# Twelve attention and feed-forward blocks on one core: Gelu and layer norm in another order, and the sums of squares copied out of PSUM

**Profile.** The page is one execution under the profiler, slowest core; times in us unless marked ns, Lnnn a source line. Parts: engine busy times, 40 slices in busy tenths (PEclk is TensorE's granted clock), DMA queues, the critical chain, the costliest instruction groups (busy, mean ns, idle before and its releaser), DMA issues.

```text
span 4310.0 us, 166378 instructions
## 1 busy us (share of the span) xinstructions
PE 3833.7 (89%) x68960; PEld 2473.8 (57%) x68960; DVE 2919.5 (68%) x4180; ACT 2893.3 (67%) x4772; POOL 2562.2 (59%) x1898
## 2 busy tenths in 40 slices
PE   4889976999999999999999999899999999999997
PEld 1344424666666666666666666666666666666664
DVE  4666634776777767676776777676777767676774
ACT  3566644767677767767676777667677777777674
POOL 2222106766677666776666776666766667766662
PEclk6799957999999999999999999999999999999998
DMA  0000004555555555555555555555555555555553
GB/s 28 2 3 3 3 20 127 162 145 150 142 166 151 150 143 143 157 153 157 143 149 145 157 151 150 148 140 155 158 150 145 144 145 158 160 148 149 143 148 97
DMA packets 329819, 548.37 MB, mean 127 GB/s; under 512 B 50000, under 2 KB 260560, under 8 KB 319440
## 3 DMA queue, kind: packets, MB, share of 16 engines
q1 hardware_dynamic: 329040, 537.34, 44.1%
HBM read 21.50 MB, written 4.19 MB: 6 GB/s over the span
## 4 chain that ended last, share of the span: by engine, by line
PE 61%; ACT 9%; DVE 9%; issue 4%; DMA 0%; POOL 0%; SPq 0%; DVEq 0%; ACTq 0%; POOLq 0%
PE s_psum L1353 8%; PE ow_psum L1406 6%; PE ov_psum L1383 6%; PE ov_psum L1331 5%; PE t_psum L1394 5%; PE t_psum L1365 4%; PE s_psum L1435 3%; PE t_psum L1318 3%; PE qk_psum L1463 3%; PE qk_psum L1296 2%; PE qk_psum L1298 2%; PE qk_psum L1297 2%; PE qk_psum L1452 2%; PE s_psum L1348 2%; PE t_psum L1320 2%
## 5 line engine op out<-in xcount | busy, mean ns | idle before, releaser
L1092 POOL TENSOR_TENSOR swapped<-swapped,rope 128x512 f32<-128x512 f32 x768 | 1116.7, 1474 | 1098.0 <-DMA swapped<-xn 1094.9
L1181 ACT ACTIVATE v_in<-t_psum 128x512 f32<-128x512 f32 x384 | 230.1, 599 | 592.1 <-PE t_psum L1320 591.0
L1548 DVE SCALAR_TENSOR_TENSOR qk_t<-norms,z 128x1024 f32<-128x1024 f32 x384 | 604.1, 1573 | 23.3 <-DMA norms<-rnx 20.9
L1098 POOL TENSOR_TENSOR z<-z,swapped 128x512 f32<-128x512 f32 x384 | 601.9, 1568 | 0.0
L1555 DVE TENSOR_REDUCE mx<-s_psum 128x8 f32<-128x512 f32 x384 | 265.2, 691 | 443.7 <-PE s_psum L1353 443.3
L1533 DVE TENSOR_TENSOR z<-qk_psum,rope 128x1024 f32<-128x1024 f32 x384 | 467.3, 1217 | 139.4 <-ACT xn L1146 138.8
L1100 POOL TENSOR_TENSOR z<-z,swapped 128x512 f32<-128x512 f32 x384 | 544.7, 1419 | 0.0
L1406 PE MATMUL ow_psum<-oT,w_o 128*128 128x512 f32 x768 | 425.3, 637 | 0.8 <-ACT oT L1176 0.8
L1146 ACT ACTIVATE xn<-qk_psum 128x1024 f32<-128x1024 f32 x384 | 390.3, 1016 | 47.9 <-PE qk_psum L1298 45.7
L1383 PEld LDWEIGHTS ov_psum<-v_sh,pT 64*32 64x32 f32 x12288 | 324.0, 107 | 158.8 <-issue 158.8
L1353 PE MATMUL s_psum<-qk_t 64*32 64x64 f32 x24576 | 390.6, 220 | 27.2 <-issue 27.2
(11 more groups left out here) (161 smaller groups left out, 8303.0 us busy)
## 6 DMA issues: line engine op xcount, KB each, us to landing
swapped<-xn SPq DMA_DIRECT2D x768, 256.0 KB
norms<-rnx SPq DMA_DIRECT2D x1536, 128.0 KB
v_sh<-v_in SPq DMA_DIRECT2D x96, 780.0 KB, 5.8
v_sh<-v_in SPq DMA_DIRECT2D x96, 195.0 KB, 5.8
stage<-in_w_qkv SPq DMA_DIRECT2D x72, 128.0 KB, 2.6
ln_x<-xres SPq DMA_DIRECT2D x48, 128.0 KB
ln_x<-xres SPq DMA_DIRECT2D x48, 127.8 KB
w_o<-in_w_o SPq DMA_DIRECT2D x12, 256.0 KB, 3.7
```

The source lines that it names most:

```text
L1092: pool.tensor_tensor(x, x, rope[:, q, 1, :], ALU.mult).then_inc(other_ready, 1)
L1098: pool.tensor_tensor(z[:, k, 0, :], z[:, k, 0, :], swapped[:, k, 0, :], ALU.add).then_inc(z_ready, 1)
L1548: dve.scalar_tensor_tensor(qk_t[:, k, :, WIN:WIN + S], rnb[:, k, :, :], RN_CLAMP, z[:, k, :, :], ALU.max, ALU.mult).then_inc(qk_ready, 1)
```

**Old kernel.**

| what | value |
|---|---|
| median of 3 runs | 4310.32 us (4291.52 to 4318.14) |
| the profiled execution's own time, its span | 4311.79 us, 4310.0 us |
| mean granted TensorE clock | 0.934 of full speed |
| busy: PE, DVE, ACT, POOL | 89%, 68%, 67%, 59% of the span |
| chain that ended last, by engine | PE 61%, ACT 9%, DVE 9%, issue 4% |
| one gate product on the chain (four matmuls, s_psum L1435) | 0.86 us |
| wait of ACT norms L1156 for ov_psum in the slot before Gelu | 0.69 us |

**Reference program.**

```python
x = x + attn_ref(layernorm(x), ...)
x = x + ffn_ref(layernorm(x), ...)

def ffn_ref(x, ...):                     # 16 heads of 64, windows of 32
    for i in range(6):
        x = attn_layer(shift_tokens(x), Wqkv[i], q_scale[i], k_scale[i], Wo[i]) + x
        x = ffn_layer(shift_tokens(x), ln_g[i], ln_b[i], W1[i], b1[i], W2[i], b2[i]) + x

def attn_layer(x, Wqkv, qs, ksc, Wo):
    q, k, v = split_heads(x @ Wqkv)
    q = l2norm(q) * qs
    k = l2norm(k) * ksc
    q = q * cos * scale + rotate_half(q) * sin * scale
    k = k * cos / scale + rotate_half(k) * sin / scale
    return local_attention(q, k, v) @ Wo

def ffn_layer(x, g, bln, W1, b1, W2, b2):
    mu = x.mean(-1, keepdims=True)
    var = ((x - mu) ** 2).mean(-1, keepdims=True)
    xn = (x - mu) / sqrt(var + 1e-05) * g + bln
    a, gate = split(xn @ W1 + b1)        # 341 columns each
    return a * gelu(gate) @ W2 + b2
```

**Change tried.** The Gelu of a batch, with its two table loads, moves one slot on and from the end of a slot to a place behind the copy of pT, ahead of the logarithm of the sums; the three Gelus become one over all three tiles, and the oT copy goes between the first load and the Gelu. The gate, up and down products of the feed-forward block move by one slot too, and the first up product goes to the banks of qk_psum with the others. In the layer norm, ScalarE's logarithm and exponential go ahead of the v_in copy and the square of the root behind it; the product of the centred rows with the root goes to GpSimd, and the gain and the shift are one ScalarE operation. VectorE copies the sums of squares out of PSUM in every slot (`keep_squares`); the logarithm and the Newton step read the copy, and TensorE's next values wait for the copy and no longer for the Newton step.

```diff
-        sq = xn[:, 4:6, :]
+        sq = ln_std[:, :, :]
...
-        gel = (xn[:, 6, :], xn[:, 7, :], ln_std[:, 0, :])
+        gel = xn[:, 4:7, :]
+        ss = xn[:, 7, 0:256]
...
+                def normalise_rows(f):
+                    pool.wait_ge(fr_ready, f + 1)
+                    pool.wait_ge(fsq_ready, f + 1)
+                    alone(pool)
+                    pool.tensor_tensor(f_c, f_c, f_v, ALU.mult).then_inc(fn_ready, 1)
...
+                    b = span.batch(s, 3)
+                    if b is not None:
+                        normalise_rows(l * B + b)
...
                 def root_of(l, n, part_of):
                     if part_of == 0:
-                        act.wait_ge(ss_done, l * U + n + 1)
-                        act.activation(log_ss.rearrange("p (k t) -> p k t", k=2), ss_psum, ACT.Ln,
-                                       scale=ROOT_SCALE * ROOT_SCALE).then_inc(log_ready, 1)
+                        act.wait_ge(ss_read, l * U + n + 1)
+                        act.activation(log_ss, ss, ACT.Ln, scale=ROOT_SCALE * ROOT_SCALE).then_inc(log_ready, 1)
...
                 def root_of_variance(f):
                     act.wait_ge(fv_ready, f + 1)
-                    act.activation(f_sq, f_v, ACT.Ln).then_inc(flog_ready, 1)
+                    act.activation(f_sq, f_v, ACT.Ln, scale=4.0).then_inc(flog_ready, 1)
                     act.wait_ge(flog_ready, f + 1)
                     act.activation(f_root, f_sq, ACT.Exp, scale=-0.5).then_inc(froot_ready, 1)
+
+                def square_of_root(f):
                     act.wait_ge(froot_ready, f + 1)
-                    act.activation(f_sq, f_root, ACT.Square).then_inc(frsq_ready, 1)
-
-                def shift_scale(l, b):
+                    act.activation(f_sq, f_root, ACT.Square, scale=2.0).then_inc(frsq_ready, 1)
+
+                def scale_shift(l, b):
                     f = l * B + b
                     act.wait_ge(fn_ready, f + 1)
                     act.wait_ge(gain_in, (layer_of(l, b) + 1) * 16)
                     alone(act)
-                    act.activation(f_xn, f_c, ACT.Identity, bias=vec[:, 1:2], scale=-0.5).then_inc(xn_ready, 1)
+                    act.activation(f_xn, f_c, ACT.Identity, bias=vec[:, 1:2], scale=vec[:, 0:1]).then_inc(xn_ready, 1)
 
                 def keep_gate(l, b, c):
                     f, m = l * B + b, FC[c]
@@ -1214,54 +1226,58 @@
                         since(act, down_done, f)
                         act.wait_ge(w2_in, (layer_of(l, b) + 1) * FFN_IN)
                         alone(act)
-                    act.activation(halves(gel[c])[0:m, :, :], spare[0:m, :, :], ACT.Identity,
+                    act.activation(halves(gel[:, c, :])[0:m, :, :], spare[0:m, :, :], ACT.Identity,
                                    bias=vec[0:m, 6 + c:7 + c]).then_inc(gate_read, 1)
 
                 def gates(f):
                     act.wait_ge(gate_read, f * 3 + 3)
-                    for c in range(3):
-                        m = FC[c]
-                        act.activation(gel[c][0:m, :], gel[c][0:m, :], ACT.Gelu).then_inc(gel_ready, 1)
-                    act.preload_act_table_set("natural_log_exp_and_others")
+                    act.activation(flat(gel), flat(gel), ACT.Gelu).then_inc(gel_ready, 1)
 
                 high_part(0, 0)
                 copy_values(0, 0)
 
                 def slot(l, s, span):
+                    burst = span.batch(s, 8)
                     if span.live(s - 3):
                         exponentials(l, s - 3)
                     if span.live(s):
                         keep_raw(l, s)
                         squares(l, s)
                     for c in range(3):
-                        b = span.batch(s, 4 + c)
+                        b = span.batch(s, 5 + c)
                         if b is not None:
                             keep_gate(l, b, c)
                     if span.live(s - 3):
                         copy_pt(l, s - 3)
+                    if burst is not None:
+                        act.preload_act_table_set("gelu_and_others")
+                        if span.live(s - 4):
+                            copy_ot(l, s - 4)
+                        gates(l * B + burst)
+                        act.preload_act_table_set("natural_log_exp_and_others")
                     if span.live(s):
                         root_of(l, s, 0)
                         root_of(l, s, 1)
-                    if span.live(s - 4):
+                    if span.live(s - 4) and burst is None:
                         copy_ot(l, s - 4)
                     if span.live(s):
                         root_of(l, s, 2)
                     if s % PAIRS == 1 and span.live(s) and span.live(s + 7):
                         high_part(l, s // PAIRS + 1)
-                    if span.live(s + 1):
-                        copy_values(l, s + 1)
                     b = span.batch(s, 1)
                     if b is not None:
                         center_squares(l * B + b)
                     b = span.batch(s, 2)
                     if b is not None:
                         root_of_variance(l * B + b)
-                    b = span.batch(s, 3)
+                    b = span.batch(s, 4)
                     if b is not None:
-                        shift_scale(l, b)
-                    b = span.batch(s, 6)
+                        scale_shift(l, b)
+                    if span.live(s + 1):
+                        copy_values(l, s + 1)
+                    b = span.batch(s, 2)
                     if b is not None:
-                        gates(l * B + b)
+                        square_of_root(l * B + b)
...
-                        since(pe, rnx_ready, n)
+                        since(pe, ss_read, n)
...
                     if span.live(n + 3):
-                        pe.wait_ge(rnx_ready, l * U + n + 4)
+                        pe.wait_ge(ss_read, l * U + n + 4)
...
-                def first_up(l, b, s, span):
-                    pe.wait_ge(gate_read, (l * B + b) * 3 + 3)
-                    pe.wait_ge(sub_ready, span.count(l, s - 3))
+                def up(l, b, chunks, s, span):
+                    f = l * B + b
+                    pe.wait_ge(own_ready, span.count(l, s))
+                    since(pe, hid_ready if chunks[0] else ffn_done, f * 3 + 2 if chunks[0] else f)
                     alone(pe)
-                    for h in range(2):
-                        ins = nc.tensor.matmul(spare[:, h, :], w_1[:, 0:FC[0]], halves(f_xn)[:, h, :], start=True, stop=True)
-                    ins.then_inc(up_done, 1)
-
-                def later_up(l, b, c, s, span):
-                    pe.wait_ge(own_ready, span.count(l, s))
-                    if c == 2:
-                        pe.wait_ge(hid_ready, (l * B + b) * 3 + 2)
-                    alone(pe)
-                    nc.tensor.matmul(qk_psum[0:FC[c], 0, :], w_1[:, 128 * c:128 * c + FC[c]], f_xn,
-                                     start=True, stop=True).then_inc(up_done, 1)
+                    for c in chunks:
+                        nc.tensor.matmul(qk_psum[0:FC[c], c % 2, :], w_1[:, 128 * c:128 * c + FC[c]], f_xn,
+                                         start=True, stop=True).then_inc(up_done, 1)
...
                     for c in range(3):
-                        b = span.batch(s, 4 + c)
+                        b = span.batch(s, 5 + c)
                         if b is not None:
                             gate_up(l, b, c, s, span)
-                    b = span.batch(s, 8)
-                    if b is not None:
-                        first_up(l, b, s, span)
                     if span.live(s - 4):
                         values(l, s - 4, span)
                     if span.live(s - 3):
@@ -1488,11 +1493,13 @@
                         sum_squares(l, s, span)
                     if span.live(s - 4):
                         t_o(l, s - 4, span)
-                    for c in range(1, 3):
-                        b = span.batch(s, 7 + c)
-                        if b is not None:
-                            later_up(l, b, c, s, span)
+                    b = span.batch(s, 9)
+                    if b is not None:
+                        up(l, b, (0, 1), s, span)
                     b = span.batch(s, 10)
+                    if b is not None:
+                        up(l, b, (2,), s, span)
+                    b = span.batch(s, 11)
                     if b is not None:
                         down(l, b, s, span)
                     if span.live(s - 2):
@@ -1534,10 +1541,15 @@
 
                 def newton(l, n):
                     dve.wait_ge(root_sq_ready, l * U + n + 1)
-                    dve.tensor_tensor(ss_psum, root_sq.rearrange("p (k t) -> p k t", k=2), ss_psum, ALU.mult).then_inc(u_ready, 1)
+                    dve.tensor_tensor(ss, root_sq, ss, ALU.mult).then_inc(u_ready, 1)
                     dve.wait_ge(u_ready, l * U + n + 1)
```

(72 more changed lines are left out.)

**Predicted.** TensorE was taken as the limit in the windowed stage, short of work only where ScalarE or VectorE falls behind. Savings of 48 x (2.2 + 1.2 - 0.2) = 154 us gave 4156 us, predicted as 4160, range 4090 to 4265 us.

**Effect.** The edit cost 6.5% of the run time.

The kernel after takes 4587.95 us (median of 4, 4570.79 to 4612.51) beside 4314.23 us for the kernel before on the same chip. The ratio is 1.065, with a 95% interval of 1.058 to 1.072: slower by about 274 us, where 4160 us was forecast.

What follows compares the result with a forecast made beforehand.

Steps and rivals of the forecast that it cites:

- The Newton steps, taken as unchanged in length: VectorE's Newton steps reading the copy: no added length counted; they only come later, holding o_t in the next slot.
- The copy, off the path before the maximum: VectorE's copy, about 0.4 us, 384 times, fits idle time ahead of the maximum; 0.2 us a batch with the end slot.
- The Gelu slot: ScalarE's slot with Gelu, 12.0 us between v_in copies: 5 us lost in each of 48 batches, 2.2 saved.
- TensorE's return at half its clock: Output products after the Gelu slot's idle time: 1.71 us where they took 0.86, TensorE returning at half clock.
- The layer norm: Three layer norm slots take 24.8 us where 22.7 would do; the change saves 1.2 of these 2.1 us a batch.
- The sum for the new order: Gelu slot and layer norm savings, 2.2 and 1.2 us in each of 48 batches, before subtracting 0.2 for copy and end slot.
- The rival, 4406 us: Copy on VectorE's chain every slot (154 us), delayed Newton steps eating Gelu's saving, 58 us norm gain left; over 1% slower: 0.06.

**Why the prediction was wrong.**

The main cause of the slowdown: the two Newton steps on VectorE took both operands from SBUF, and in that form they waited for GpSimd's instructions to end. They grew from 419 and 425 ns to 742 and 967 ns in the mean. The product behind them, qk_t, has two SBUF operands in both kernels and went from 1573 to 1786 ns. With the Newton steps put back on PSUM (and TensorE's wait for them), and the copy kept, the kernel took 4217 us instead of 4588: 371 us, with the steps at 421 and 424 ns and qk_t at 1529. With GpSimd's products and sums cut to 32 columns of 512, and VectorE's program untouched, the steps were back at 416 and 425 ns in the median and the kernel took 4122 us, in one run; part of the rotation is left out there. With both done it took 4174 us. So SBUF as the place of the operands costs nothing once most of GpSimd's work is left out, and leaving it out gains 42 us where the steps are on PSUM and 466 us where they are in SBUF. The 371 us outweigh the 157 us that the new order gains by itself.

In the Trainium skill the page "SBUF — State Buffer", section "Who interferes with whom", has the rule: a VectorE instruction with two SBUF inputs contends with a GpSimd instruction that reads SBUF, and the section "SBUF: two separate sides" calls the shared port pair an exclusive lock, held for the whole instruction. The trace agrees: 220 of the 384 second Newton steps took over 0.6 us, and all of them ended 0.28 to 0.29 us after the GpSimd instruction that they had started in, and a GpSimd sum took 2.25 us beside qk_t where its neighbours took 1.28 to 1.47 us.

Step by step:

- The Newton steps, taken as unchanged in length. This is the step that failed. The sum had 0.2 us a batch for the copy and the slot at the end and, without a reason, nothing at all for the steps that read the copy. Put back on PSUM they gave 371 us, or 7.7 us a batch. The trace before held the warning. The Newton steps with their PSUM operand ran within 15 ns of each other, though 281 of the 384 second steps started inside a GpSimd instruction. VectorE's operations with two SBUF operands did not: qk_t ran from 1212 to 2366 ns, and the layer norm's two Newton steps on 128x512 took 1184 and 1061 ns in the mean where the subtraction with one operand in PSUM, of the same size, took 677.
- The copy, off the path before the maximum. Right in kind, wrong in size. With the Newton steps on PSUM, the kernel with the copy takes 4217 us and the one without 4153 us, so the copy costs 64 us in 384 slots, 1.3 us a batch, where at most 0.2 was counted. VectorE's idle time ahead of the maximum took up much of it: 323 us with the copy, 471 without. But ScalarE's logarithm now waits for the copy, and the copy for o_t and the rotation product ahead of it in VectorE's queue: the logarithm's wait is 476 us in all, where it waited 273 us for TensorE's sums without the copy. That this wait makes up the 64 us is likely and was not tried apart.
- The Gelu slot (from one v_in copy of ScalarE to the next, with both table loads between them), 2.2 us of 5 saved in each batch. That slot bears it out: with the new order alone it went from 12.0 to 9.8 us in the median. But the slot behind it went from 8.8 to 9.7 us, so the two together save 1.3 us. The later Newton steps and the layer norm's subtraction, which moved into that slot, both stand there, and what each costs was not measured.
- TensorE's return at half its clock. Borne out: in one Gelu slot of the kernel before TensorE did nothing from 2039 to 2041 us of the timeline, and from 2042 to 2044 us the granted clock was 0.50 (1.2 GHz). The output products took 1061 ns each in the median of the Gelu slots and 594 ns in the other slots. With the new order alone they take 594 ns in the Gelu slots too, and the mean granted clock is 0.957 for 0.934.
- The layer norm, 1.2 us a batch. It was read from the fourth to the sixth slot behind Gelu's, and with the new order alone these take 23.2 us for 24.7 in the sum of their medians. But the norm's steps have moved a slot nearer to Gelu, and the first to the third slot behind it take 28.6 us for 28.1. The round of eight slots fell from 74.6 to 71.8 us in the mean, 2.8 us in all; how much of that belongs to the norm was not measured apart.
- The sum for the new order. Its two terms, the Gelu slot and the layer norm, made 48 x (2.2 + 1.2) = 163 us, and the new order alone gained 157 us (4153 us for 4310). The total is near, and so is the Gelu slot by itself, but the split between the terms isn't shown, and a round of eight slots gains 2.8 us where 3.4 were counted, so part of the agreement is luck. The copy then takes 64 us, and its use by the Newton steps 371 us: 4310 - 157 + 64 + 371 = 4588 us. That sum closes by itself, since each term is the difference of two measured kernels.
- The rival, 4406 us. It had the copy on VectorE's chain in every slot, and the delay behind Gelu eating the gain. It named the right engine and the wrong cost. The copy, 0.42 us each time, is 161 us in all and could at most cancel what the order gains; the kernel lost 274 us.

In the old order, with the copy and its Newton steps put in alone, the kernel took 4792 us: they cost 482 us, more than the 435 us in the new one. Why the old order suffers more wasn't tried; its steps were slower (900 and 1136 ns in the mean).

**What to carry to other kernels.**

Moving a VectorE operand from PSUM to SBUF is no neutral step where GpSimd is busy: count an operation as having one or two SBUF operands, and price the second kind by the longest GpSimd instruction that it can start in. Here that was 1.3 to 1.5 us, for a step of 0.42. The trace of the kernel before hints at it without a run: look for operations of one shape whose maximum is far over their minimum, and at the instructions of the other engine that end just before they do. A change with two independent halves is priced half by half. The half that "only copies" has the readers of the copy to be priced too.

**What was not expected of the hardware.**

- The waiting falls on whichever comes second, by whole instructions. VectorE steps of 0.42 us took up to 1.59 us beside GpSimd, and GpSimd's sum 2.25 us beside qk_t.
- Neither engine's idle time shows it. It is counted as busy: VectorE's busy time rose by 514 us, and from 1200 us on no wait of VectorE is put down to GpSimd.
- The engine that waits in the end is a third one. From 1200 us on TensorE's sums of squares waited 11 us in all for VectorE's o_t before and 349 us after, with o_t itself about 691 ns long in both.
- A VectorE operation with one operand in PSUM was not held up: in the kernel before, none of the 281 second Newton steps that started inside a GpSimd instruction took more than 427 ns.
